# Two tiles of the fullest expert run ahead of the routing tables, with pre-filled rows and the output bias by matmul

### Which function is being tuned?

```python
x = x + attn(layernorm(x))            # softmax(Q K^T / 16 + causal mask) V
h = layernorm(x) @ W_in + b_in
topv, topi = top_k(softmax(h @ W_gate + b_gate), 2); topv = topv / sum(topv)
mid = relu(einsum('nd,edh->neh', h, W1) + b1)
eout = einsum('neh,ehd->ned', mid, W2) + b2
out = x + einsum('ne,ned->nd', route, eout) @ W_out + b_out
```

### What does the change do?

- Routed rows are no longer padded behind the count: 17 DMAs (fill) of 8 x 128 x 2 rows of 1028 bytes, 2.1 MB each, write the whole of routed_rows with pad rows, two at the start and one behind each load of a block of x. A unit's scatter waits for the fill with its number.
- After unit 8 VectorE picks the expert with most rows so far (choose_star). Tiles 0 and 1 are that expert's first 512 rows; their rows and weights are loaded behind the last score product, and both tiles use one load of the weights.
- The first layer of tile 0 (its weights' splits, the transposes, four quarters of matmuls, the relus) is put into the plan's last steps. The tables, now for 37 tiles, are built inside tile 0.
- Filler matmuls ahead of tile 0 (22 and 12 in the source) are gone.
- In the last stage the bias comes from a matmul of K = 2 and 512 columns into each of 16 banks; GpSimd's 16 additions are gone.

The diff, without changes of indentation, cut to its core:

```diff
+    EARLY = 2
+    TT = NTILES - EARLY
+    STAR_U = 8
...
+    for anchor, item in ((("qk", NT - 1, NCH - 1), ("first_loads",)), (("pv", NT - 1, 3), ("w1h",)),
+                         (("tp", NT - 1, 5), ("w1l", 0)), (("tp", NT - 1, 6), ("w1l", 1)),
+                         (("pv", NT - 1, 5), ("w2h", 0)), (("pv", NT - 1, 5), ("x0t",)),
+                         (("pv", NT - 1, 6), ("x0l",)), (("pv", NT - 1, 6), ("x0h",)),
+                         (("pv", NT - 1, 7), ("hq", 1)), (("pv", NT - 1, 7), ("hq", 0)),
+                         (("fin", NT - 1), ("rq", 0)), (("ln2", NH, 2), ("rq", 1)), (("fT", NH), ("w2h", 2)),
+                         (("fT", NH), ("rq", 2)), (("fT", NH), ("hq", 2)), (("t", NH, 1), ("rq", 3)),
+                         (("t", NH, 1), ("hq", 3)),
+                         (("ln2", NH, 2), ("w2l", 0)), (("place", NH, 2), ("w2l", 2))):
+        plan.insert(plan.index(anchor) + 1, item)
...
+            def fill(u):
+                if u >= 2:
+                    sp.wait_ge(padded[u % 2], 16 * (u // 2))
+                sp.dma_start(xs[0:E * REGION, :].rearrange("(e u p a) d -> u p e (a d)", e=E, a=2, p=P)[u],
+                             pad[:].rearrange("p a d -> p (a d)").unsqueeze(1).to_broadcast([P, E, 2 * ROW]))\
+                  .then_inc(padded[u % 2], 16)
...
+            fill(0)
+            fill(1)
...
+                if it[0] == "xT" and it[1] + 2 <= NH:
+                    fill(it[1] + 2)
...
+                elif it == ("place", STAR_U + 2, 0):
+                    sp.wait_ge(star_ready, 1)
+                    star_r = sp.snap(sp.value_load(star_at[0:1, 0:1], min_val=0, max_val=(E - 1) * REGION))
+                    star_e = sp.snap(sp.value_load(star_at[0:1, 1:2], min_val=0, max_val=E - 1))
+                elif it[0] == "first_loads":
+                    sp.wait_ge(scores_full, chunk0[NT])
+                    sp.wait_ge(b1_stored, 16)
+                    for t in range(EARLY):
+                        sp.dma_start(xr[t][:], xs[bass.ds(star_r + t * TS, TS), :].rearrange(
+                            "(a q) d -> q a d", q=P)).then_inc(in_x[t], 16)
+                        if t == 0:
+                            sp.dma_start(w1r[1], W1[bass.ds(star_e, 1), :, :].rearrange(
+                                "a (c q) n -> q (a c) n", q=P)).then_inc(in_w1[1], 16)
+                            sp.dma_start(w2r[1], W2[bass.ds(star_e, 1), :, :].rearrange(
+                                "a (c q) n -> q (a c) n", q=P)).then_inc(in_w2[1], 16)
+                    for t in range(EARLY):
+                        sp.dma_start(b1s[t][:], b1d[bass.ds(star_e, 1), :, :].rearrange("a q c -> q (a c)"))\
+                          .then_inc(in_b[t], 16)
...
-                    elif it == ("place", NH - 2, 0):
...
-                        sp.wait_ge(counted, 1)
-                        for e in range(E):
-                            r = sp.snap(sp.value_load(pad_row[0:1, e:e + 1], min_val=0,
-                                                      max_val=E * REGION - 2 * TS))
-                            sp.dma_start(xs[bass.ds(r, 2 * TS), :].rearrange("(p a) d -> p a d", p=P),
-                                         pad[:].unsqueeze(1).to_broadcast([P, 2 * TS // P, ROW])).then_inc(padded, 16)
...
-                        if u == NH - 1:
-                            pool.wait_ge(padded, 16 * (E + 1))
+                    pool.wait_ge(padded[u % 2], 16 * (u // 2 + 1))
...
-                keep_warm(pe, ps_o[0], 22)
+                elif kind == "hq":
+                    quarter(0, 0, it[1], True)
+                elif kind == "x0t":
+                    pe.wait_ge(scores_out, chunk0[NT])
...
+            keep_warm(pe, ps_x, 16)
+            keep_warm(pe, ps_c[0], 20)
...
+                    pe.matmul(ps_y[k % NR][:], ones_row[:], bo[:].rearrange("k t d -> k (t d)"),
+                              start=True, stop=False)
...
+            def choose_star():
+                count, most, first, index = (tabe[:, k, :] for k in range(4))
+                link(dve, dve.tensor_tensor(count, cnt[0:1, :], base[0:1, :], ALU.subtract))
...
+                dve.scalar_tensor_tensor(star[:, 3, :], star[:, 0, :], float(EARLY * TS), base255[0:1, :],
+                                         ALU.mult, ALU.add)
+                link(dve, dve.tensor_tensor(tabj[:, 0, :], star[:, 0, :], base[0:1, :], ALU.mult))
+                link(dve, dve.tensor_tensor(tabj[:, 1, :], star[:, 0, :], index, ALU.mult))
+                link(dve, dve.tensor_reduce(star_top[:], tabj[:, 0:2, :], AX.X, ALU.add))
+                dve.tensor_copy(star_at[:], star_top[:]).then_inc(star_ready, 1)
...
+            def make_tables():
...
-                        if not last and q < DC:
-                            split_w1(t + 1, 1 - p, q)
+                    if splits and q < DC and not late:
+                        split_w1(t, 1 - p, q)
                 if not last:
                     rows_lo(t + 1)
+                if late:
+                    for c in range(DC):
+                        split_w1(t, 1 - p, c)
+                if splits:
                     for q in range(HQ):
-                            split_w2(t + 1, 1 - p, q)
...
-                for c in range(DC):
-                    split_w1(0, 0, c)
-                rows_lo(0)
-                for q in range(HQ):
-                    split_w2(0, 0, q)
-                tile(0, 0, True, False)
-                tile(1, 1, True, False)
+            for p in range(2):
+                dve.wait_ge(x2_stored[p], 16 * NH)
+            tile(0, 0, True, False, False, True)
+            tile(1, 1, True, False, late=True)
...
-                for h in range(NH):
-                    xt = xall[:, 2 * h:2 * h + 2, :]
-                    pool.tensor_tensor(xt, xt,
-                                       bo[:].unsqueeze(1).to_broadcast([P, 2, D]), ALU.add).then_inc(xb_done, 1)
...
             dve.tensor_tensor(wo[1][:], wor[:], f32(wo[0][:]), ALU.subtract).then_inc(wo_lo, 1)
+            dve.scalar_tensor_tensor(bo[:], f32(bo_hi[:]).unsqueeze(1).to_broadcast([2, 2, D]), bo_sign[:, 0:1],
+                                     bo_raw[:, 1, :].unsqueeze(1).to_broadcast([2, 2, D]),
+                                     ALU.mult, ALU.add).then_inc(bo_done, 1)
...
-                        dve.wait_ge(xb_done, k + 1)
+                    if k == 0:
+                        dve.wait_ge(xall_in, 16 * (NT // XG))
```

More of the change, by code:

```diff
@@ L214, in build_kernel @@
         base255 = sbk("base255", [P, E], F32)
-        tau_i = sbk("tau_i", [P, NTILES], I32)
-        tau = sbk("tau", [P, NTILES], F32)
+        tau_i = sbk("tau_i", [P, TT], I32)
+        tau = sbk("tau", [P, TT], F32)
         cnt = sbk("cnt", [P, E], F32)
@@ L230, in build_kernel @@
         route_w = sbk("route_w", [P, NT, K2], F32)
-        tile_row = sbk("tile_row", [1, NTILES], I32)
-        tile_expert = sbk("tile_expert", [1, NTILES], I32)
-        pad_row = sbk("pad_row", [1, E], I32)
+        star = sbk("star", [1, 4, E], F32)
+        star_top = sbk("star_top", [1, 2], F32)
+        star_at = sbk("star_at", [1, 2], I32)
+        star_ready = sem("star_ready")
+        tile_row = sbk("tile_row", [1, TT], I32)
+        tile_expert = sbk("tile_expert", [1, TT], I32)
         scores = sbk("scores", [P, NS, CH], F32)
@@ L270, in build_kernel @@
             Wi = [sb(f"Wi{k}", [P, DC, GW], F32R) for k in "hl"]
-            pad = sb("pad", [P, ROW], F32)
+            pad = sb("pad", [P, 2, ROW], F32)
             b1_rows = sb("b1_rows", [P, P], F32)
@@ L359, in build_kernel @@
             scattered = sem("scattered")
-            counted = sem("counted")
-            padded = sem("padded")
+            padded = [sem(f"padded{p}") for p in range(2)]
+            pad_tile = sem("pad_tile")
             b1_in = sem("b1_in")
@@ L438, in _ @@
[L438 to L476, removed]
-                        pool.tensor_copy(trow[:, at, :, D], target[:, tiles, :]).then_inc(t_ready, 1)
-                    elif it[0] == "place" and it[2] == 1:
-                        u = it[1]
-                        at, tiles = slots_of(u, NT), tiles_of(u)
-                        pool.wait_ge(slots_ready, u + 1)
-                        if u == NH - 1:
-                            pool.wait_ge(padded, 16 * (E + 1))
-                        pool.wait_ge(t_ready, tiles.stop + u + 1)
-                        for s in range(at.start, at.stop):
-                            for k in range(K2):
-                                pool.indirect_dma_start(
-                                    xs, bass.IndirectOffsetOnAxis(ap=slot[:, tiles.start + s - at.start, k:k + 1],
-                                                                  axis=0),
-                                    trow[:, s, k, :], None, bounds_check=E * REGION - 1).then_inc(scattered, 16)
-                pool.wait_ge(scattered, 16 * K2 * NT)
@@ new lines, in build_kernel @@
+        HQ = HC // 2
```

(286 more changed lines are left out.)

1375 lines of the change are left out of this document (644 added, 731 removed).

### What did one profiled run look like?

The page is one execution under the profiler, slowest core; times in us unless marked ns, Lnnn a source line. Parts: engine busy times, 40 slices in busy tenths (PEclk is TensorE's granted clock), DMA queues, the critical chain, the costliest instruction groups (busy, mean ns, idle before and its releaser), DMA issues.

```text
span 1099.2 us, 21079 instructions
## 1 busy us (share of the span) xinstructions
PE 1049.6 (95%) x6919; PEld 950.9 (87%) x6919; DVE 900.2 (82%) x2339; ACT 549.7 (50%) x1218; POOL 214.0 (19%) x265
## 2 busy tenths in 40 slices
PE   7999999999999999999669999999999999999948
PEld 7888888888888888888569999999999999999838
DVE  6988887877777777676469999999999999999588
ACT  3434444443444434344326666656656656656234
POOL 1001111110111111011112222223223223222350
PEclk9999999999999999999889999999999999999969
DMA  3212111110111010001976766766776676676657
GB/s 94 77 49 68 58 59 46 57 49 24 59 49 39 25 44 31 29 29 39 173 209 216 251 228 214 245 238 214 232 252 208 218 263 214 219 252 221 185 193 246
DMA packets 118366, 154.37 MB, mean 140 GB/s; under 512 B 14940, under 2 KB 100126, under 8 KB 118304
## 3 DMA queue, kind: packets, MB, share of 16 engines
q1 hardware_dynamic: 111488, 136.76, 39.1%
q0 software_dynamic: 6816, 16.83, 4.3%
HBM read 123.85 MB, written 31.54 MB: 141 GB/s over the span
## 4 chain that ended last, share of the span: by engine, by line
PE 90%; DVE 5%; DMA 1%; ACT 1%; issue 1%; POOL 0%; POOLq 0%; DVEq 0%
PE ps_e L1159 13%; PE ps_o L697 10%; PE ps_h L39 7%; PE ps_h L40 7%; PE ps_h L41 7%; PE ps_e L1161 7%; PE ps_s L39 5%; PE ps_s L41 5%; PE ps_s L40 5%; PE ps_o L699 5%; PE ps_t L682 5%; PE ps_m L39 2%; PE ps_m L41 2%; PE ps_m L40 2%; PE ps_x L1129 2%; PE ps_o L246 1%
## 5 line engine op out<-in xcount | busy, mean ns | idle before, releaser
L1159 PE MATMUL ps_e<-w,midTh 128*128 128x512 f32 x624 | 225.4, 404 | 0.0
L1094 ACT ACTIVATE mid<-ps_h,b1s 128x256 f32<-128x256 f32 x312 | 132.1, 480 | 164.0 <-PE ps_h L41 159.4
L1161 PE MATMUL ps_e<-w,midTl 128*128 128x256 f32 x624 | 175.5, 281 | 0.0
L1062 POOL DMA_INDIRECT expert_rows<-esb,eidx x78 | 103.2, 1323 | 355.0 <-DVE esb L1217 333.6
L1159 PEld LDWEIGHTS ps_e<-w,midTh 128*128 128x128 f32 x624 | 117.4, 188 | 27.2
L534 ACT ACTIVATE scores<-scores,negm 128x512 f32<-128x512 f32 (+2 forms) x144 | 98.8, 687 | 80.6 <-DVE negm L817 80.6
L1161 PEld LDWEIGHTS ps_e<-w,midTl 128*128 128x128 f32 x624 | 118.3, 190 | 0.0
L811 DVE CUSTOM_DVE_ANT_0 scores<-ps_s,causal 128x512 f32<-128x512 f32 (+2 forms) x144 | 92.9, 645 | 26.9 <-PE ps_s L41 17.1
L1201 DVE TENSOR_TENSOR midTl<-mid,midTh 128x512 fp32r<-128x512 f32 x156 | 108.0, 692 | 5.3
L487 POOL DMA_INDIRECT routed_rows<-trow,slot x64 | 62.9, 983 | 236.2 <-DVE slot L897 208.8
L697 PE MATMUL ps_o<-V,PT0h 128*128 128x512 f32 x272 | 103.0, 412 | 1.9 <-DVE PT0l L824 1.8
(11 more groups left out here) (228 smaller groups left out, 2861.4 us busy)
## 6 DMA issues: line engine op xcount, KB each, us to landing
scores<-in_L_ffn_W_dram SPq DMA_DIRECT2D x40, 1024.0 KB, 7.4
w1r<-in_L_ffn_W_dram SPq DMA_DIRECT2D x19, 1024.0 KB, 5.1
w2r<-in_L_ffn_W_dram SPq DMA_DIRECT2D x19, 1024.0 KB, 7.3
xr<-routed_rows SPq DMA_DIRECT2D x39, 257.0 KB, 2.8
yt<-expert_rows SPq DMA_DIRECT2D x16, 512.0 KB, 6.3
b2s<-in_L_ffn_b_dram SPq DMA_DIRECT2D x39, 128.0 KB, 3.0
routed_rows<-pad SPq DMA_DIRECT2D x8, 514.0 KB, 11.2
xn<-in_L_attn_x_dram SPq DMA_DIRECT2D x16, 256.0 KB, 2.9
```

What stands on the lines that cost most here:

```text
L1062: pool.indirect_dma_start(yk, bass.IndirectOffsetOnAxis(ap=eidx[p][:, s:s + 1], axis=0), esb[p][:, s, :], None, bounds_check=K2 * S - 1, o ...
L1094: r = nc.scalar.activation(mid[:, h, :], ps_h[q % 2][:, k * TS:(k + 1) * TS], ACT.Relu, bias=b1s[p][:, h:h + 1])
L1159: pe.matmul(ps_e[p][s][:], mh, w2[p][:, h].rearrange("q k d -> q (k d)"), start=(h == 0), stop=False)
L1161: last = pe.matmul(ps_e[p][s][:, 0:D], ml, w2[p][:, h, 0, :], start=False, stop=(h == HC - 1))
```

### What were the times without the change?

| | |
|---|---|
| median of 3 runs | 1100.6 us (1099.32 to 1101.09) |
| the profiled execution | 1101.04 us, span 1099.2 us, mean granted clock 0.981 |
| TensorE busy | 1049.6 us (95%) |
| VectorE busy | 900.2 us (82%) |
| ScalarE, GpSimd busy | 549.7 us (50%), 214.0 us (19%) |
| DMA | 154.37 MB, mean 140 GB/s |

### What did the forecast say?

TensorE was taken to bound attention and the tiles, its pace unchanged; savings at three places where it starves, less added costs, summed to -18.5 us, and 2 us for the clock around 550 us gave about 1080 us, between 1066 and 1094.

### Faster or slower?

The kernel needs nearly the same time, 0.44% less.

The changed kernel takes 1094.62 us (median of 8 runs, 1092.58 to 1100.15) against 1100.32 us before, a ratio of 0.9956 with a 95% interval of 0.9944 to 0.9967: 5.7 us faster, where 20 us were forecast, and just above the 1094 us that was the upper end of the forecast. Its profiled execution took 1100.15 us, the longest of the eight, so the early loss read from it is probably some microseconds larger than in the median.

A forecast was written before the change was run, and what follows sets the result against it.

The forecast's parts named there:

- the price of the fills: SyncE's queue: first two fills delay the third block of x by 5 us, the later ones cost 1 us in all.
- The bias matmul: Last stage: 16 bias matmuls, each at half the 0.44 us of four transposes, add 3.5 us.
- The clock in the last stage: Last stage: the shorter pause at clock 0.69 gives 2 us.
- the weighing: Last stage: two operations lasting 14.29 us, held up by GpSimd's bias; about 1 us left, 13 us back.
- The pads behind the count: End of attention: scatter waits 10.31 us behind pad DMAs; without them it lands in some 3 us, 7 us back.
- Running two tiles ahead of the tables: Around tile 0: first layer fills routing's waits, tables and tile 2's loads hide; 10 us back, less 2 us for splits and relus.

### Why was the prediction right in its direction and wrong in its size?

The forecast was 1080 us, 20 us faster than before; the kernel got 5.7 us faster. The waits that were to go did go, but three terms of the sum were mis-sized, and the price of the fills is the one that failed most.

**The main cause is the place of the fills in SyncE's queue.** The forecast priced the 17 fills of 2.1 MB at 5 us for the third block of x and 1 us for the rest. In the profiled execution they cost 16.5 us within the first 85 us, and 13.2 and 13.7 us in those of two variants with the same fills. With the same fills and bytes issued later (paced: each behind the load of the rows that a gated unit needs), the kernel took 1081.43 us instead of 1094.62 us, 13.2 us less. Three things were missing in the price:

- A second load was hit. Besides the third block of x (10.86 us to land) the first read of the saved rows stood behind a fill (11.03 us). The forecast gave all later fills 1 us; such loads landed in 2.8 us before. VectorE stood idle for 4.72 us at the first and 5.32 us at the second.
- TensorE's clock was left out there. After 10 us in which it was busy for only 3.80, the granted clock was 0.50, and the next 10 us held 39 matmuls where there had been 63. How much this adds varies: in the execution of the kernel without the bias, with the same fills in the same place, those 10 us held 60 matmuls at a granted clock of 0.89.
- VectorE had little slack. It was busy 9.55 of 10 us between 30 and 40 us before the change, and the lost time was not made up by the 8th load of x.

The Trainium skill (DMA: Bandwidth & Descriptors, "Queues, rings and completion order") says that on each DMA engine the descriptors of a queue are consumed in ring order. The trace agrees: the load issued at 12.76 us landed at 23.6 us, behind 4.5 MB that were issued from 6.79 us on.

**The bias matmul costs 0.5 us, not 0.22 us.** The forecast took half of four transposes' 0.44 us, or 3.5 us for 16. With the matmul a unit of the last stage takes 2.49 us, without it 1.99 us; leaving the bias out gave 1085.88 us, 8.7 us less. The estimate had no row for such a matmul; the trace has 0.43 us from its start to that of the next one.

**The clock in the last stage was forecast at -2 us and gave nothing back.** The granted clock is 0.50 when the products with W_out begin, before the change and after it. From the first of these products to the last output it took 33.3 us before (from 1062.57 us) and 42.9 us after (from 1052.05 us): 9.6 us more, 8 us of them for the bias matmuls, and the rest at the low clock, which lasted for two units. In the executions with the fills paced and with the old pads put back, where this stage is the same, it lasted for about one unit, and the products took 41.2 and 40.5 us, so that the clock cost and gave about nothing.

The rest of the last stage can be read from the chain. From the results' landing to the first product 15.6 us were saved (17.8 us before, 2.2 us after), of which 13.4 us are the weighing. But the results landed 11.2 us after the last tile's result, against 8.1 us before; the load of results took 5.73 us instead of 3.88 us, and SyncE issued it 0.9 us after the last store had landed, where it had gone out at once. The forecast had nothing for these 3.1 us, and their cause was not tried. Together, -15.6 + 3.1 + 9.6 = -2.9 us.

**What held.** GpSimd's 16 additions do hold up VectorE's weighing: put back in place of the bias matmul, they stretched two operations from 0.88 us to 14.18 us and the kernel to 1098.19 us. The Trainium skill (SBUF — State Buffer, "SBUF: two separate sides") calls the pair of ports that both engines share an "exclusive lock, not a bandwidth split", which holds for a VectorE operation with two SBUF inputs too, as the weighing is, against a GpSimd operation that reads SBUF, as the additions do. The 14.18 us against 0.88 us agree that VectorE is blocked. By the same section of the Trainium skill the lock is held for one instruction; here one operation was held over some eleven additions, so the measurement decides on the length, and why it is so long was not tried.

The pads behind the count do hold up the last scatters: with them put back the wait was 10.71 us and the kernel 6.5 us slower than with paced fills. Running two tiles ahead of the tables shortened the stretch from the last attention matmul to the last tile's result by 9.0 us, where 8 us were forecast, although tile 2 now waits: a load of 9.71 us for tile 3's weights stands in the chain, because ScalarE's program splits them inside tile 2. This part was read from the traces and not isolated; in the four executions of the variants the stretch is 10.1 to 12.0 us shorter than before the change.

That the kernel with paced fills takes 1081.43 us, so near the forecast of 1080 us, is in part luck. Its profiled execution has the fills at 0.2 us by the 8th load of x (6 us forecast), attention to its last matmul 4.8 us shorter (7 us), the stretch up to the last tile's result 11.3 us shorter (8 us) and the last stage 4.6 us shorter (11.5 us): errors of both signs that cancel.

### What carries over to other kernels?

A bulk write that nobody waits for still has a price if it is put ahead of a small load in the same queue; issue it behind the load that is needed next, where time is left before the load after it is needed, and price the engines' lost clock with the wait. When a wait is removed, do not count on the full clock behind it: here the first products ran at half clock before the change and after it. A matmul added to fold in a bias is priced by the interval that it opens between its neighbours in a trace, not by a share of another operation's time.

### What did the runs show of the hardware?

- Behind the matmul of 2 rows and 512 columns the next weight load starts late. TensorE's weight loads of the changed kernel around one bias matmul (start, duration, idle time before):

```profile
1073.44 0.18 PEld L1096 LDWEIGHTS ps_y<-bo,ones_row 2*128 2x128 f32 x1 [0.17 <-issue]
1073.86 0.19 PEld L39 LDWEIGHTS ps_y<-woh,midTh 128*128 128x128 f32 x1 [0.24 <-issue]
1073.97 0.19 PEld L40 LDWEIGHTS ps_y<-wol,midTh 128*128 128x128 f32 x1
```

  The load at 1073.86 us begins 0.42 us after that of the bias, when the next matmul also starts; the load behind it runs under a matmul, 0.11 us later. Why the load is not taken ahead here was not tried, nor how the 0.5 us divide between this and the 512 columns.
- One weighing operation on VectorE, 0.48 us by itself, was held until GpSimd's run of additions was over, not only through one of them. With the additions put back (the operations on VectorE from 1040 to 1062 us: shortest, median and longest in ns; then GpSimd's run: start, duration):

```profile
L1428 DVE SCALAR_TENSOR_TENSOR moe<-yt,route_w,mid x6: 472/474/13773, 1043.9 to 1060.9; 128x256 f32<-128x256 f32 x6
```

```profile
1037.85 19.55 POOL L714 TENSOR_TENSOR xall<-xall,bo_rows 128x512 f32<-128x512 f32 x16
```

  The one that began at 1043.9 us took 13.77 us, up to 1057.7 us; the additions, 1.25 us each, ended at 1057.4 us. In the kernel before the change the longest took 13.89 us.
- With the fills issued behind the loads of the gated units' rows, they left the pace of attention alone: in the 10 us of the first fill TensorE did 61 matmuls, before the change 60 in the same 10 us, and the 8th load of x came 0.2 us later.
